# Fused mixing, FFN and LoRA kernel: block 0's results at chunks 9 to 13, weight sums spread earlier, paired rows in the x and W loads

**Trace summary.** The page is one execution under the profiler, slowest core; times in us unless marked ns, Lnnn a source line. Parts: engine busy times, 40 slices in busy tenths (PEclk is TensorE's granted clock), DMA queues, the critical chain, the costliest instruction groups (busy, mean ns, idle before and its releaser), DMA issues.

```text
span 237.3 us, 2818 instructions; the slowest of 8 cores (233.2 to 237.3 us)
## 1 busy us (share of the span) xinstructions
PE 226.1 (95%) x1129; PEld 210.6 (89%) x1129; DVE 147.3 (62%) x199; ACT 74.4 (31%) x116; POOL 1.2 (0%) x15
## 2 busy tenths in 40 slices
PE   8999999999999997999999999999999999999960
PEld 7888889999999996999999999999999999999940
DVE  3579997769988989927965683557514946111120
ACT  3577569962019034113411240141105000000000
POOL 1000000000000000000000000000000000000000
PEclk9999999999999999999999999999999999999996
DMA  6799999920899120595776223452270060101102
GB/s 163 198 287 329 322 304 305 312 97 0 216 278 324 42 78 29 142 287 173 154 167 185 100 75 116 121 142 75 78 223 2 0 149 4 38 8 33 38 16 23
DMA packets 19573, 33.43 MB, mean 141 GB/s; under 512 B 1504, under 2 KB 17128, under 8 KB 19304
## 3 DMA queue, kind: packets, MB, share of 16 engines
q1 hardware_dynamic: 17688, 30.61, 43.9%
q10 hardware_dynamic: 1872, 2.63, 3.9%
HBM read 29.05 MB, written 4.19 MB: 140 GB/s over the span
## 4 chain that ended last, share of the span: by engine, by line
PE 57%; DMA 10%; SPq 9%; DVE 8%; ACT 7%; issue 4%; ACTq 0%; DVEq 0%
PE ps L714 19%; PE ps L715 19%; PE ps L716 19%; DMA w_first<-in_w_tiles 10%; SPq L271 5%; ACT res L395 3%; ACT w_hi L336 2%; SPq L279 2%; DVE acc L484 2%; SPq L292 1%; DVE res L624 1%; DVE u_lo L457 1%; DVE res L544 1%; DVE res L615 1%; DVE w_lo L457 1%
## 5 line engine op out<-in xcount | busy, mean ns | idle before, releaser
L714 PE MATMUL ps<-w_hi,x_hi 128*128 128x436 f32 (+1 forms) x316 | 115.0, 364 | 2.0 <-ACT wsum_bc L336 1.4
L715 PE MATMUL ps<-w_lo,x_hi 128*128 128x436 f32 (+1 forms) x316 | 114.3, 362 | 0.0
L716 PE MATMUL ps<-w_hi,x_lo 128*128 128x436 f32 (+1 forms) x316 | 114.2, 361 | 0.0
L714 PEld LDWEIGHTS ps<-w_hi,x_hi 128*128 128x128 f32 x316 | 59.6, 188 | 6.4 <-issue 3.0
L716 PEld LDWEIGHTS ps<-w_hi,x_lo 128*128 128x128 f32 x316 | 59.5, 188 | 3.5
L715 PEld LDWEIGHTS ps<-w_lo,x_hi 128*128 128x128 f32 x316 | 59.5, 188 | 3.3
L336 ACT ACTIVATE w_hi<-w_raw 128x872 fp32r<-128x872 f32 (+1 forms) x33 | 30.2, 933 | 68.2 <-DMA w_raw<-in_w_tiles 37.6
L484 DVE TENSOR_TENSOR acc<-acc,w_raw 128x872 f32<-128x872 f32 (+1 forms) x29 | 30.8, 1061 | 13.7 <-DMA w_raw<-in_w_tiles 13.7
L457 DVE TENSOR_TENSOR w_lo<-w_raw,w_hi 128x872 fp32r<-128x872 f32 (+1 forms) x33 | 35.0, 1061 | 5.5 <-ACT w_hi L336 5.5
L457 DVE TENSOR_TENSOR u_lo<-ps,u_hi 128x876 fp32r<-128x876 f32 (+2 forms) x12 | 10.6, 911 | 26.1 <-ACT u_hi L336 26.1
L624 DVE TENSOR_TENSOR res<-ps,res 128x436 f32<-128x436 f32 (+3 forms) x21 | 11.3, 559 | 22.9 <-PE ps L716 22.4
(11 more groups left out here) (100 smaller groups left out, 121.8 us busy)
## 6 DMA issues: line engine op xcount, KB each, us to landing
w_raw<-in_w_tiles SPq DMA_DIRECT2D x21, 436.0 KB, 6.1
w_raw<-in_w_tiles SPq DMA_DIRECT2D x12, 438.0 KB, 13.7
res<-in_x_rows SPq DMA_DIRECT2D x3, 872.0 KB, 7.0
x_raw<-in_x_t SPq DMA_DIRECT2D x5, 512.0 KB, 12.9
x_raw<-in_x_t SPq DMA_DIRECT2D x6, 256.0 KB, 7.3
out<-res SPq DMA_DIRECT2D x7, 218.0 KB, 3.7
w_first<-in_w_tiles SPq DMA_DIRECT2D x3, 436.0 KB, 9.5
res<-in_w_tiles SPq DMA_DIRECT2D x5, 219.0 KB, 7.0
```

The costliest lines, as they stand in the source:

```text
L714: mm(dst, a_hi, m_hi, start=start, stop=False)
L715: mm(dst, a_hi, m_lo, start=False, stop=False)
L716: return mm(dst, a_lo, m_hi, start=False, stop=stop)
```

**Starting point.**

| | us |
|---|---|
| median of 3 runs | 238.95 (238.61 to 239.84) |
| the profiled execution | 239.08 |
| its span, slowest core (7) | 237.3 |
| spans of cores 0 to 6 | 233.6, 237.0, 233.8, 235.7, 236.1, 233.2, 235.6 |
| granted TensorE clock, cores 0 to 7 | 0.987 to 0.994 |
| TensorE busy | 226.1 (95%) |
| VectorE, ScalarE busy | 147.3, 74.4 |
| DMA share, 18 to 30 us | 1.00 |
| TensorE waits for x_lo, cores 7 and 1 | 0.5, 1.9 |

**Reference program.**

```python
# cond: attention over 8 kernels gives each batch a 128x128 matrix and a bias
h = gelu(embedding @ W0 + b0); h = gelu(h @ W1 + b1)
att = softmax(h @ W2 + b2)
agg_w = einsum('bk,koi->boi', att, weight); agg_b = att @ bias_k
y = einsum('boi,bih->boh', agg_w, x) + agg_b[:, :, None]        # x: 32 x 128 x 2048
# ffn with LoRA experts
base_out = einsum('bsd,od->bso', y, W_base) + b_base
weights = sparsemax(einsum('bsd,ed->bse', y, W_router) + b_router)
h = einsum('bsd,edr->bser', y, lora_A)
expert_out = einsum('bser,bse,ero->bso', h, weights, lora_B)
out = x + base_out + expert_out
```

**Patch.** The LoRA split (`LORA_SPLIT`) stands one pair of chunks earlier, the transposes come after chunk 8 instead of 9, and the output products of block 0 after chunks 9, 10, 11 and 13 instead of 11 to 14. `AHEAD`, which says how far ScalarE and VectorE work ahead on W, is lower by up to two pairs in places. The sums are spread after chunk 12 in block 1 and after chunk 8 in the later ones, instead of 14; ScalarE copies them ahead of the stores of its step, and the stores stand one step later. The biased rows (`add_bias`) stay at step 7. In the loads of pairs of chunks, partition p takes rows 2p and 2p+1 of the pair's 256 rows, in x and in W alike, where it took row p of each chunk: two rows that lie side by side in memory, 3,488 or 4,096 bytes instead of two pieces of 1,744 or 2,048. The sum over the rows stays the same.

```diff
-LORA_SPLIT = 4
-AHEAD = [None, [3, 3, 4, 4, 4, 5, 5, 6], [6, 6, 7, 7, 7, 7, 7, 7], [7, 7, 7, 7, 7, 7, 7, 7]]
+LORA_SPLIT = 3
+AHEAD = [None, [3, 3, 4, 4, 3, 3, 4, 5], [5, 6, 6, 7, 7, 7, 7, 7], [7, 7, 7, 7, 7, 7, 7, 7]]
...
+BIAS_AT = 7
...
-SPREAD0_AT, LOW_AT, HWT_AT, MIX0_AT = 3, 5, 9, [11, 12, 13, 14]
+SPREAD0_AT, LOW_AT, HWT_AT, MIX0_AT = 3, 5, 8, [9, 10, 11, 13]
 MIX_AT = [2, 3, 4, 5]
-SPREAD_AT = 14
+SPREAD_AT = [None, 12] + [8] * (BLOCKS - 2)
...
             i = c0 % CHUNKS
-            return src[i:i + c1 - c0, :, :].rearrange("c p n -> p c n")
+            if i < SINGLES:
+                return src[i:i + c1 - c0, :, :].rearrange("c p n -> p c n")
+            return src[i:i + 2, :, :].rearrange("c p n -> (c p) n").rearrange("(p j) n -> p j n", j=2)
...
+                if j == SPREAD_AT[n] // 2:
+                    copy_wsum(n)
                 for b in range(BATCH):
-                    if j == (MIX0_AT if n == 1 else MIX_AT)[b] // 2:
+                    if j == (MIX0_AT if n == 1 else MIX_AT)[b] // 2 + 1:
                         store(n - 1, b)
-                if j == SPREAD_AT // 2:
-                    copy_wsum(n)
...
-                if j == SPREAD_AT // 2:
+                if j == BIAS_AT:
                     add_bias(n)
...
-                if n >= 1 and c == SPREAD_AT:
+                if n >= 1 and c == SPREAD_AT[n]:
                     spread_sums(n)
```

**After the run.** Faster: a run takes 0.57% less time than it did.

| | before | after |
|---|---|---|
| median of 11 runs, us | 238.95 (237.69 to 239.84) | 237.13 (236.62 to 238.49) |
| ratio, 95% interval | | 0.9943 (0.9922 to 0.9963) |
| profiled execution, us | 239.08 | 237.12 |
| slowest core's span, us | 237.3 (core 7) | 235.3 (core 4) |
| DMA packets | 19,573 | 17,653 |

The kernel is 0.6 per cent faster: 1.4 us by the ratio (0.9 to 1.9), 1.8 us by the two medians. Ratios leave out executions in which the cores of one die ran at a lower granted clock, or that were over 1.5 per cent above the fastest of the same kernel.

A forecast was written before the change was run, and what follows sets the result against it. The prediction took TensorE to bound the kernel, busy for 226 of 237.3 us. It summed 238.95 - 1.6 (wait before block 2) - 0.3 (loads) = 237.0 us, range 235.4 to 238.7 us.

The forecast's parts named there:

- a copy queued behind a store: End of block 1: ScalarE copies the spread sums only after a store; TensorE idles 1.39 us before block 2.
- 1.6 us off the slowest core: Wait before block 2 removed: slowest core falls from 237.3 to about 235.7 us, as core 4 ends at 236.1.
- The 0.3 us for longer pieces in the loads: First 30 us: longer runs of x and W per partition may shorten transfers that TensorE waits for; 0.3 us.
- Nothing from the earlier spread in later blocks: Later blocks: spreading at chunk 8 moves work that made nobody wait; gain nothing.
- The chain to the first product, just in time: First output product: starts two chunks sooner, near 73.8 us, with hwt_lo done near 73.3.
- a stall there as the way to a slower kernel: After chunk 9: chain not sooner on slowest core, TensorE idles up to 2.8 us, about 240.2 us; slower 0.06.

**Why the prediction was right.**

**The cause: a copy queued behind a store.** The forecast said that TensorE idles at the end of block 1 because ScalarE copies the spread sums only after a store that waits for VectorE's last result. That is the main cause of the whole gain, and it is shown: moving the copy alone ahead of the stores, with products, spread and loads as before, gave 0.9951 (0.9925 to 0.9977), against 0.9943 (0.9922 to 0.9963) for the full change. Both bring the time from the first spread to block 2 down to 34.7 us on every core, where it was 35.2 us on six cores, 36.2 and 37.4 us on two. With the full change the copy starts 7.7 us sooner on the core whose first spread came at the same time in both executions (85.15 instead of 92.86), not about 5 as forecast; nothing hung on that.

**Why some cores waited longer: a late pair of W.** VectorE's last result of block 0, and with it the copy, came late where the first pair of W of block 2 came late. ScalarE took this pair up 15.2 us after the first spread on the core that then waited 2.5 us, 14.1 us after it on the core that waited 1.4 us, and 9.2 to 12.9 us after it on the six cores that waited 0.4 us. The two late cores before and one of the others (timelines of cores 1, 7 and 4; their first spreads started at 57.17, 57.09 and 58.30):

```profile
72.36 0.93 ACT L336 ACTIVATE w_hi<-w_first 128x872 fp32r<-128x872 f32 x1 [4.16 <-DMA w_first<-in_w_tiles]
```

```profile
71.15 0.94 ACT L336 ACTIVATE w_hi<-w_first 128x872 fp32r<-128x872 f32 x1 [3.82 <-DMA w_first<-in_w_tiles]
```

```profile
70.75 0.94 ACT L336 ACTIVATE w_hi<-w_first 128x872 fp32r<-128x872 f32 x1 [3.83 <-DMA w_first<-in_w_tiles]
```

This is read from one execution; why the transfer lands at different times on different cores wasn't tried.

**The size: 1.95 us forecast, 1.4 us (0.9 to 1.9) by the ratio.** The direction and the mechanism held, the forecast size lies at the edge of the interval, and its working has a slip and two terms that were too small. It took 1.6 us off the slowest core, by letting the core that waited 1.4 us fall until another core, with 0.4 us of this wait and a span of 236.1, was the last. But a core that loses a wait of 1.4 us falls from 237.3 to 235.9, so the forecast's own numbers give 1.4 us. And it took the length of the wait as all that a core gains. The traces put the gain of an ordinary core at 0.53 to 0.57 us before block 2 and 0.13 to 0.15 us after its start, 0.7 us in sum instead of 0.4. On the core with the span of 236.1 the end of block 1 looked like this before:

```profile
92.78 0.36 PE L716 MATMUL ps<-w_hi,x_lo 128*128 128x438 f32 x1
93.54 0.44 PE L714 MATMUL ps<-w_hi,x_hi 128*128 128x436 f32 x1 [0.41 <-ACT wsum_bc L336]
93.81 0.36 PE L715 MATMUL ps<-w_lo,x_hi 128*128 128x436 f32 x1
```

The two matmuls around the wait start 0.76 us apart, and 0.19 without it; the first matmul after the wait took 0.27 us to the next instead of 0.20. On that core the moment of the first spread was the same in both executions (58.30 and 58.28 us), and its span fell from 236.1 to 235.3 us, 0.8 us for a gain of 0.7. The cores that are late with the results of block 0 gained more, 1.7 us on one and 2.8 us on another. With these gains taken off the spans before, the slowest core would end at 235.6 us, an estimate: 1.7 us less. So the slip and the terms that were too small nearly cancelled in the 1.6 us, and that is luck. So is it that the core named by the forecast was the slowest one after: which core ends last also hangs on the first piece (56.3 to 58.8 us) and on the tail behind the last matmul (5.0 to 8.0 us), and both differ between executions. The gain to be counted on is 0.7 us, and late cores add to it when they are the last. Over many executions with the copy alone moved, the mean span of all cores fell by 0.8 us and that of the slowest core by 1.4. That the median after, 237.1 us, lies so close to the forecast 237.0 is luck too: the two medians are 1.8 us apart, the ratio says 1.4, and 0.3 us of the forecast was for the loads, where no gain shows.

**The 0.3 us for longer pieces in the loads: not borne out.** The paired rows cut the DMA packets from 19,573 to 17,653, in ten loads of W and five of x; all of these belong to x and to blocks 0 and 1, which the forecast had in view. Alone they gave 0.999 (0.9961 to 1.002), which by itself can't exclude 0.3 us. But the first spread didn't come sooner: its mean over the cores is 57.4 and 57.9 us in the two kernels with paired rows and 57.2 to 57.6 in the four without. And in the stretch of 18 to 30 us, where TensorE waits for x_lo, the mean rates over the cores are 324 and 310 GB/s with paired rows and 306 to 317 without, so no difference shows. From 6 to 46 us they are 309 and 304 against 294 to 302: a small rise at most, with no earlier first spread behind it. The windows of 18 to 24 and 24 to 30 us (columns from the right: GB/s, DMA share, granted clock) of the kernel before, on core 7:

```profile
18.00:24.00 6.00, 5.50 (x28) 4.89 (x27) 5.55 (x11) 4.58 (x6) 0.00 (x0) 1.00 1.00 334
24.00:30.00 6.00, 6.00 (x31) 5.20 (x29) 5.61 (x8) 3.00 (x4) 0.00 (x0) 1.00 1.00 322
```

and with the full change, on core 4:

```profile
18.00:24.00 6.00, 6.00 (x32) 5.36 (x31) 5.86 (x12) 4.68 (x6) 0.00 (x0) 1.00 1.01 324
24.00:30.00 6.00, 6.00 (x31) 5.38 (x30) 5.96 (x9) 2.94 (x3) 0.00 (x0) 1.00 0.99 314
```

A DMA share of 1.00 was read as room that longer pieces would free. The bytes per second didn't rise in this stretch, so the number of pieces isn't what limited them there. The Trainium skill, "DMA: Bandwidth & Descriptors", section "Where 436 GB/s comes from", puts the limit of the memory at about 358 GB/s for a core, half of what a memory stack gives the two cores on it; the 314 to 334 GB/s here lie just below that, which fits, though no run varied the number of cores that read.

**Nothing from the earlier spread in later blocks: right to 0.05 us.** From block 2 to the last matmul the copy alone gave 135.90 us against 136.00, the full change 135.85. What made the last 0.05 us wasn't tried.

**The chain to the first product, just in time: right, with less margin on some cores.** The first output product needs hwt_lo, the low part of the weighted LoRA activations. The forecast had hwt_lo ready near 73.3 us and the product near 73.8, and named a stall there as the way to a slower kernel. In the trace of the full change hwt_lo ends 0.86 to 0.89 us ahead of the product on the eight cores. With the same order and the old loads, one core of eight did idle 0.41 us there, lost 0.64 us before block 2, and was that execution's slowest core by 0.3 us. So the stall exists, but far below the 2.8 us that the forecast gave it, since the chain did move up: the split of lora_b now stands ahead of the first W pair of block 2. On the core whose first spread came at the same time in both executions, hwt_lo ended at 74.00 us instead of 76.42. The line before:

```profile
75.73 0.69 DVE L457 TENSOR_TENSOR hwt_lo<-ps,hwt_hi 128x512 fp32r<-128x512 f32 x1
```

**What the products two chunks sooner are for.** They aren't needed for the gain, as the copy alone shows. They are needed only for the spread after chunk 12, which the gain doesn't need either: with that spread and the old products TensorE waited 1.0 to 3.7 us for VectorE's first result, and the kernel took 1.007 (1.0038 to 1.0102) of before.

**What to carry to other kernels.**

Where an engine runs a fixed list, look for a short operation that another engine waits for and that stands behind a long wait of its own engine; moving that one line may be worth as much as a new schedule. When a wait that a few cores have is removed, count for the whole kernel what every core gains (0.7 us here) and add the rest only as far as the other cores' spans allow. Full DMA engines don't say that longer pieces will help. See in the counts of packets which loads really got longer pieces, and compare the rate over all cores, since one core's rate in one stretch lay anywhere from 275 to 337 GB/s in the same kernel.

**What wasn't expected of the hardware.**

Some waits of TensorE cost far more than their length, because the granted clock fell with them. With the spread after chunk 12 and the old products, one core idled 3.7 us and took 5.05 us more for block 1 than the core that idled 1.0 us, for 2.67 us more of waiting. The windows of that core (columns: us; TensorE busy and its count; weight loads, VectorE, ScalarE, GpSimd; granted clock, DMA share, GB/s):

```profile
82.00:84.00 2.00, 0.30 (x2) 0.00 (x0) 2.00 (x3) 0.00 (x0) 0.00 (x0) 1.00 0.00 0
84.00:86.00 2.00, 0.03 (x1) 0.06 (x1) 2.00 (x4) 0.00 (x0) 0.00 (x0) 0.60 0.00 0
86.00:88.00 2.00, 2.00 (x7) 1.94 (x8) 1.58 (x2) 1.36 (x2) 0.00 (x0) 0.50 0.22 77
88.00:90.00 2.00, 2.00 (x8) 1.86 (x7) 0.76 (x2) 0.00 (x0) 0.00 (x0) 0.50 0.03 10
90.00:92.00 2.00, 2.00 (x9) 1.83 (x8) 0.00 (x0) 0.00 (x0) 0.00 (x0) 0.69 0.19 67
92.00:94.00 2.00, 2.00 (x14) 1.92 (x13) 0.90 (x2) 0.01 (x1) 0.00 (x0) 1.00 0.00 0
```

The granted clock falls to 0.50, 1.2 GHz, during the idle time, and stays there until about 91 us, through 5 us of full work; a matmul of 438 columns starts every 0.37 us instead of every 0.20. The cost of the clock is the 2.4 us by which the extra time exceeds the extra wait. The Trainium skill, "TensorE: Matmul & The Clock Gate", section "HAM oscillation — how this bites in real kernels", tells of the same for waits for DMA transfers, after which the array starts again at half its clock; the trace agrees, here with a wait for VectorE. The length of the wait doesn't settle it in these traces. In the same run, and beside the same core that idled 1.0 us, a wait of 2.2 us cost 1.5 us on top of the longer wait, with a granted clock of 0.63 and 0.51 in the two stretches of 2 us after 84 us, and one of 1.7 us cost nothing on top, at 1.00. But the core of the kernel before that waited 2.5 us for the copy kept 1.00 throughout and lost only 2.7 us. Its windows (columns as above):

```profile
92.00:94.00 2.00, 0.00 (x1) 0.00 (x0) 2.00 (x4) 0.15 (x1) 0.00 (x0) 1.00 0.00 0
94.00:96.00 2.00, 1.48 (x8) 1.42 (x8) 2.00 (x2) 2.00 (x4) 0.00 (x0) 1.00 0.22 77
```

The clock falls likewise once at the start on one core of the kernel before, which idled 2.0 us for its first W and had a granted clock of 0.57 from 8 to 12 us.
